# Three-pass products that wait for each operand part at the pass that reads it, with another start order and flattened weight layouts

### What is the reference?

```python
# x (2,512,128); cond_8 (2,8); FF = 512; 16 heads of 64; 8 experts, top 2
def reference(x, cond_8, ...):
    x = x + attn(cond(x, cond_8, ...), ...)
    x = x + ffn(cond2(x, cond_8, weight, mask, bias), ...)   # 512 rows: batch 0 of x
...
# cond: top-2 of softmax(router_logits) per batch; a shared MLP and the chosen ones:
#   out += w_e * (gelu_tanh(x @ gate_e) * (x @ up_e)) @ down_e
# attn: q,k,v = x @ Wq,Wk,Wv; random-feature attention:
def _softmax_kernel_feats(data, proj, is_query):
    dn = 1.0 / jnp.sqrt(jnp.sqrt(jnp.float32(data.shape[-1])))
    ratio = 1.0 / jnp.sqrt(jnp.float32(proj.shape[0]))
    data_dash = jnp.einsum('bnhd,md->bnhm', data * dn, proj)
    diag = jnp.sum(jnp.square(data), axis=-1, keepdims=True) * (dn * dn) / 2.0
    if is_query:
        mx = jnp.max(data_dash, axis=-1, keepdims=True)
    else:
        mx = jnp.max(data_dash)
    return ratio * (jnp.exp(data_dash - diag - mx) + EPS_KERN)
#   kv = kf^T v; num = qf kv; den = qf sum(kf); out1 = LN(x + (num/den) Wo)
#   out = LN(out1 + elu(out1 @ W1 + b1) @ W2 + b2)
# cond2: x @ (sum_g y_g * weight_g * mask)^T + bias
# ffn: per token 2 of 8 experts: w * gelu(x @ w1_e) @ w2_e, scattered back, plus bias
```

### Which lines change?

`mm3` now runs high x high first, then low x high, then high x low, and takes the semaphores of the two low parts as arguments, waited for just before the pass that reads them. The first pass waits for the high parts only; waits that cannot be new within a weight block are left out. The router's logits move to the head of ScalarE's DMA queue, ahead of one 128-column piece each of the gate and up weights (256 columns before); the remaining columns go to the SyncE queue behind the first half of x. Down weights, second-layer weights and the fold operands are laid out on the host so that each partition reads one contiguous run. The lists of steps of all four engines are reordered; `fold_vo` 0 stands after `c_in` 6 and `c_out` 3 instead of after `c_in` 8 and `c_out` 5.

```diff
--- before.py
+++ after.py
@@ -75,47 +75,48 @@
 
 ORDER = {
     "tensor": """
-        c_in 0-3, c_out 0, c_in 4, c_out 1-2, c_in 5-6, c_out 3-4, c_in 7, c_out 5, c_in 8, fold_vo 0-1, c_out 6,
-        c_in 9, fold_vo 2, c_out 7, c_in 10-11, fold_vo 3, c_out 8-9, c_in 12-13, c_out 10-11, c_in 14, c_out 12,
-        fold_m 0, c_in 15-16, c_out 13-14, c_in 17-18, c_out 15-16, fold_m 1, c_in 19-20, c_out 17-18, c_in 21-22,
-        c_out 19, y_tok 0, c_in 23, c_out 20-21, fold_m 2-3, c_out 22-23, k_proj 0-7, k_max 0, y_tok 1, k_max 1,
-        q_proj 0-3, ks 0, g 0, kvo 0, q_tr 0, q_proj 4, q_tr 1, attn 0, q_tr 2, attn 1, q_tr 3, attn 2, ks 1, attn 3,
-        g 1, ln_norm 0, w1 0-3, q_tr 4, q_proj 5, w2 0-3, q_proj 6, ln_norm 1, q_proj 7, c2 0, f_in 0-1, kvo 1,
-        f_in 2-3, f_out 0, f_in 4, f_out 1-2, q_tr 5, f_in 5-6, f_out 3-4, q_tr 6, f_in 7, attn 4-5, f_out 5, q_tr 7,
-        f_out 6-7, attn 6, f_in 8, attn 7, f_in 9-10, f_out 8, f_in 11-12, f_out 9-11, f_in 13-14, f_out 12, ln_norm 2,
-        f_in 15-16, w1 4-5, f_in 17-18, f_out 13-14, w1 6-7, f_out 15-16, f_in 19-20, f_out 17, f_in 21-22, f_out 18,
-        w2 4, f_out 19-21, f_in 23-24, f_out 22, f_in 25, w2 5-6, f_in 26, f_out 23, w2 7, f_out 24, f_in 27-28,
-        f_out 25, f_in 29, f_out 26, f_in 30-31, f_out 27, ln_norm 3, f_out 28-31""",
+        c_in 0-2, c_out 0, c_in 3, c_out 1, c_in 4, c_out 2, c_in 5, c_out 3, c_in 6, fold_vo 0, c_out 4, c_in 7-8,
+        c_out 5, c_in 9, c_out 6-7, c_in 10-11, fold_vo 1, c_out 8-9, c_in 12-13, c_out 10, fold_vo 2, c_out 11,
+        c_in 14-15, c_out 12-13, fold_m 0, c_in 16, c_out 14, c_in 17, fold_vo 3, c_in 18, c_out 15, c_in 19, fold_m 1,
+        c_out 16-17, c_in 20-21, c_out 18-19, c_in 22-23, c_out 20, y_tok 0, c_out 21-23, k_proj 0-3, fold_m 2-3,
+        k_proj 4-7, k_max 0, y_tok 1, k_max 1, q_proj 0-3, ks 0, g 0, kvo 0, q_tr 0, q_proj 4, q_tr 1, attn 0, q_tr 2,
+        attn 1, q_tr 3, attn 2, ks 1, attn 3, g 1, ln_norm 0, w1 0-3, q_tr 4, q_proj 5, w2 0-3, q_proj 6, ln_norm 1,
+        q_proj 7, c2 0, f_in 0-1, kvo 1, f_in 2-3, f_out 0, f_in 4, f_out 1, f_in 5, f_out 2-3, f_in 6-7, f_out 4-5,
+        q_tr 5, f_in 8-9, f_out 6-9, f_in 10, q_tr 6, f_in 11, attn 4-5, q_tr 7, attn 6-7, f_in 12-13, f_out 10-11,
+        f_in 14, f_out 12-13, f_in 15, f_out 14, f_in 16, ln_norm 2, f_out 15, f_in 17-18, f_out 16, f_in 19, w1 4,
+        f_in 20, f_out 17, f_in 21, w1 5-7, f_in 22, f_out 18-21, f_in 23, w2 4-7, f_out 22, f_in 24-25, f_out 23,
+        f_in 26, f_out 24, f_in 27, f_out 25, f_in 28-29, ln_norm 3, f_out 26, f_in 30-31, f_out 27-31""",
     "scalar": """
-        router 0, c_in 0, w_split 0-1, c_in 1, h_split 0, d_split 0, h_split 1, c_in 2, h_split 2, d_split 1, c_in 3-4,
-        h_split 3-4, w_split 2, c_in 5-6, w_split 3, h_split 5-6, c_in 7, h_split 7, fold_vo 0, c_in 8, h_split 8,
...
-        q_tr 6-7, w_split 18, f_in 8, w_split 19-20, f_in 9-16, w1 4-5, elu 4-5, f_in 17, w1 6-7, f_in 18-20, elu 6,
-        f_in 21-22, w_split 21, f_in 23-24, elu 7, f_in 25-31""",
+        router 0, c_in 0, w_split 0, d_split 0, w_split 1, h_split 0, c_in 1, h_split 1, c_in 2, h_split 2, d_split 1,
+        c_in 3, h_split 3, c_in 4, h_split 4, w_split 2-3, c_in 5-6, h_split 5-6, c_in 7, h_split 7, c_in 8, w_split 4,
...
+        q_tr 0, q_proj 4, q_tr 1-2, k_exp 7, q_tr 3, q_exp 4, g 1, w1 0-1, elu 0, w1 2-3, elu 1-3, q_proj 5, q_exp 5,
+        w_split 14-16, q_proj 6-7, q_exp 6, f_in 0, q_tr 4, w_split 17, f_in 1-2, kvo 1, f_in 3-7, w_split 18-20,
+        q_tr 5, f_in 8-9, q_exp 7, f_in 10, q_tr 6, f_in 11, q_tr 7, f_in 12-19, w1 4, f_in 20-21, w1 5-6, elu 4-5,
+        w1 7, elu 6-7, w_split 21, f_in 22-23, exp_table 0, f_in 24-31""",
     "vector": """
-        x_split 0, router 0, route 0, c_in 0, w_split 0, c_in 1, h_split 0-1, c_in 2, x_split 1, h_split 2, c_in 3-4,
-        h_split 3-4, c_in 5-6, h_split 5-6, c_in 7, x_bias 0, h_split 7, c_in 8, h_split 8, c_in 9, h_split 9, c_in 10,
...
+        router 0, route 0, x_split 0, w_split 0, c_in 0, h_split 0, c_in 1, h_split 1, c_in 2, x_split 1, h_split 2,
+        c_in 3, h_split 3, c_in 4, h_split 4, c_in 5-6, h_split 5-6, c_in 7, h_split 7, c_in 8-9, h_split 8-9,
+        c_in 10-11, h_split 10, moe_coef 0, h_split 11, c_in 12, c2_acc 0, c_in 13, c2_acc 1, h_split 12-13, c_in 14,
...
@@ -424,6 +425,10 @@
 
             return (s_m, folded.index(key) + 1) if key in folded else split_done(loaded.index(key))
 
+        def high_ready(key):
+
+            return (s_mh, folded.index(key) + 1) if key in folded else (s_wh, loaded.index(key) + 1)
+
         def by_vector(m):
 
             return m == 0 or m >= FIRST_EXPERT
@@ -490,15 +495,12 @@
                 if n >= DRING:
                     sp.wait_ge(*second_read(n - DRING))
                 dst, arrived, _ = second(n)
-                sp.dma_start(dst.rearrange("p (c d) -> p c d", c=C), src).then_inc(arrived, 16)
-
-            def rows(w):
-                return w.rearrange("(c p) d -> p c d", p=P)
+                sp.dma_start(dst, src).then_inc(arrived, 16)
 
             sp.dma_start(xT[:, 0:S], t["xT"][:, 0:S]).then_inc(d_x[0], 16)
-
-            sp.dma_start(lg[:, :, :], t["cond_8"].rearrange("(o b) e -> o b e", o=1).broadcast_to([P, B, E])).then_inc(d_lg, 16)
-            load_second(0, rows(t["shared_down"]))
+            sp.dma_start(stage[0][:, P:FF], t["gate_rest"]).then_inc(d_st[0], 16)
+            sp.dma_start(stage[1][:, P:FF], t["up_rest"]).then_inc(d_st[1], 16)
+            load_second(0, t["shared_down"])
             sp.dma_start(xT[:, S:N], t["xT"][:, S:N]).then_inc(d_x[1], 16)
 
             sp.wait_ge(s_rti, B)
@@ -508,30 +510,28 @@
                 sel = bass.DynSlice(chosen[q - 1], 1)
                 load(2 * q, t["skill_gate"][sel].rearrange("o p f -> (o p) f"))
                 load(2 * q + 1, t["skill_up"][sel].rearrange("o p f -> (o p) f"))
-                load_second(q, t["skill_down"][sel].rearrange("o (c p) h -> p (o c) h", p=P))
+                load_second(q, t["skill_down"][sel].rearrange("o p f -> (o p) f"))
 
             load_mlp(1)
             sp.wait_ge(s_bd, 1)
             for i in range(2):
                 sp.dma_start(projbd[i * DH:(i + 1) * DH, i * M:(i + 1) * M], t["projT"]).then_inc(d_fold, 16)
-            sp.dma_start(wvT, t["wvT"].rearrange("(a p) d -> p a d", p=DH)).then_inc(d_fold, 16)
-            sp.dma_start(wo, t["wo"].rearrange("(a p) d -> p a d", p=DH)).then_inc(d_fold, 16)
-            sp.dma_start(wqT, t["wqT"].rearrange("(a p) d -> p a d", p=P)).then_inc(d_fold, 16)
-            sp.dma_start(wkT, t["wkT"].rearrange("(a p) d -> p a d", p=P)).then_inc(d_fold, 16)
+            for w, name in ((wvT, "wvT"), (wo, "wo"), (wqT, "wqT"), (wkT, "wkT")):
+                sp.dma_start(w.rearrange("p a d -> p (a d)"), t[name]).then_inc(d_fold, 16)
             sp.dma_start(vec[:, :], t["vec"]).then_inc(d_vec, 16)
             sp.dma_start(mix, t["moe_idx"].rearrange("(o s) k -> o s k", o=1).broadcast_to([E, S, TOPK])).then_inc(d_moe, 16)
             sp.dma_start(mw, t["moe_w"].rearrange("(o s) k -> o s k", o=1).broadcast_to([E, S, TOPK])).then_inc(d_moe, 16)
             sp.dma_start(c2w, t["c2wT"]).then_inc(d_c2, 16)
             sp.dma_start(c2m[:, :], t["c2mT"]).then_inc(d_c2, 16)
             sp.dma_start(w1[:, :], t["W1"]).then_inc(d_w12, 16)
-            sp.dma_start(w2[:, :, :], rows(t["W2"])).then_inc(d_w12, 16)
+            sp.dma_start(w2.rearrange("p c d -> p (c d)"), t["W2"]).then_inc(d_w12, 16)
             for q in range(2, MLPS):
                 load_mlp(q)
             for m in range(2 * MLPS, FIRST_EXPERT):
                 kind, u = loaded[m]
                 load(m, t[kind][:, u * HALF:(u + 1) * HALF])
             for e in range(DRING - 1):
-                load_second(MLPS + e, rows(t["moe_w2"][e]))
+                load_second(MLPS + e, t["moe_w2"][e])
 
             sp.wait_ge(s_ce, 1)
             sp.dma_start(t["ce"], cet).then_inc(d_cet, 16)
@@ -631,10 +631,9 @@
             def fn(out, in_, f, **k):
                 return nc.scalar.activation(out, in_, f, **k)
 
-            act.dma_start(stage[0][:, 0:RAW * P], t["shared_gate"][:, 0:RAW * P]).then_inc(d_g0, 16)
-            act.dma_start(stage[1][:, 0:RAW * P], t["shared_up"][:, 0:RAW * P]).then_inc(d_u0, 16)
-            act.dma_start(stage[0][:, RAW * P:FF], t["shared_gate"][:, RAW * P:FF]).then_inc(d_st[0], 16)
-            act.dma_start(stage[1][:, RAW * P:FF], t["shared_up"][:, RAW * P:FF]).then_inc(d_st[1], 16)
+            act.dma_start(lg[:, :, :], t["cond_8"].rearrange("(o b) e -> o b e", o=1).broadcast_to([P, B, E])).then_inc(d_lg, 16)
+            act.dma_start(stage[0][:, 0:P], t["gate_first"]).then_inc(d_g0, 16)
+            act.dma_start(stage[1][:, 0:P], t["up_first"]).then_inc(d_u0, 16)
             for name, i in steps("scalar"):
                 if name == "router":
                     act.wait_ge(s_rts, 1)
@@ -747,11 +746,15 @@
```

(114 more changed lines are left out.)

### What does the profiler show before the change?

The page is one execution under the profiler, slowest core; times in us unless marked ns, Lnnn a source line. Parts: engine busy times, 40 slices in busy tenths (PEclk is TensorE's granted clock), DMA queues, the critical chain, the costliest instruction groups (busy, mean ns, idle before and its releaser), DMA issues.

```text
span 234.4 us, 3319 instructions
## 1 busy us (share of the span) xinstructions
PE 219.8 (94%) x1053; PEld 161.5 (69%) x1053; DVE 166.8 (71%) x338; ACT 147.1 (63%) x239; POOL 104.4 (45%) x79
## 2 busy tenths in 40 slices
PE   7799999999999997799899989967999999999995
PEld 5378778888888885664679635954678856576763
DVE  2786455588789995779699866879959374264565
ACT  2965477678546547988873128568794445986540
POOL 2324039165306996599999750318750042000010
PEclk9999999999999999999999999999999999999999
DMA  4499994510000000000530119100010101010002
GB/s 144 133 221 236 307 290 111 160 46 5 0 0 0 3 0 0 1 3 3 224 134 3 34 22 325 60 0 0 0 46 5 45 0 45 3 45 0 0 3 90
DMA packets 16961, 16.07 MB, mean 69 GB/s; under 512 B 1304, under 2 KB 13592, under 8 KB 16816
## 3 DMA queue, kind: packets, MB, share of 16 engines
q1 hardware_dynamic: 16368, 15.34, 22.6%
q10 hardware_dynamic: 576, 0.52, 0.6%
HBM read 15.32 MB, written 0.54 MB: 68 GB/s over the span
## 4 chain that ended last, share of the span: by engine, by line
PE 72%; POOL 9%; DMA 6%; DVE 4%; SPq 3%; issue 3%; ACT 1%; ACTq 0%; POOLq 0%
PE bank L752 14%; PE bank L754 13%; PE bank L753 13%; PE bank L955 10%; DMA kf<-in_wkT 4%; PE bank L898 4%; POOL prod L610 3%; PE bank L919 3%; PE bank L911 3%; POOL kfs L596 3%; PE bank L863 3%; PE bank L758 3%; POOL qf L602 2%; DMA lg<-in_cond 2%; PE bank L804 2%
## 5 line engine op out<-in xcount | busy, mean ns | idle before, releaser
L752 PE MATMUL bank<-xy,wring 128*128 128x512 f32 x76 | 35.5, 467 | 3.0 <-DVE xy L1163 1.7
L632 ACT ACTIVATE hs<-bank 128x512 f32<-128x512 f32 x32 | 18.8, 598 | 18.5 <-PE bank L754 16.8
L754 PE MATMUL bank<-xy,wring 128*128 128x512 f32 x76 | 29.9, 393 | 0.0
L753 PE MATMUL bank<-xy,wring 128*128 128x512 f32 x76 | 29.7, 391 | 0.0
L572 POOL TENSOR_TENSOR wring<-fbuf,wring 128x512 fp32r<-128x512 f32 x13 | 16.8, 1295 | 28.0 <-ACT wring L632 28.0
L632 ACT ACTIVATE sq<-bank 128x512 f32<-128x512 f32 x32 | 19.2, 600 | 15.5 <-PE bank L754 15.2
L632 ACT ACTIVATE qf<-bank 128x512 f32<-128x512 f32 x40 | 23.9, 598 | 7.9 <-PE bank L754 6.7
L752 PE MATMUL bank<-wring,xy 128*128 128x512 f32 x64 | 25.8, 404 | 1.8 <-ACT sq L632 1.8
L955 PE MATMUL bank<-hs,dring 128*128 128x512 f32 x56 | 27.1, 592 | 0.0
L754 PE MATMUL bank<-wring,xy 128*128 128x512 f32 x64 | 25.0, 391 | 0.0
L753 PE MATMUL bank<-wring,xy 128*128 128x512 f32 x64 | 25.0, 390 | 0.0
(11 more groups left out here) (145 smaller groups left out, 484.4 us busy)
## 6 DMA issues: line engine op xcount, KB each, us to landing
dring<-in_moe_w SPq DMA_DIRECT2D x8, 256.0 KB, 3.1
kf<-ce_scratch SPq DMA_DIRECT2D x1, 2048.0 KB, 7.0
kf<-in_moe_w SPq DMA_DIRECT2D x8, 256.0 KB, 4.6
fbuf<-in_skill_gate SPq DMA_DIRECT2D x4, 256.0 KB, 6.9
fbuf<-in_skill_up SPq DMA_DIRECT2D x4, 256.0 KB, 6.9
dring<-in_skill_down SPq DMA_DIRECT2D x4, 256.0 KB, 7.2
xT<-in_xT SPq DMA_DIRECT2D x2, 256.0 KB, 4.6
kf<-in_wvT SPq DMA_DIRECT2D x1, 512.0 KB, 5.7
```

What stands on the lines that cost most here:

```text
L632: return nc.scalar.activation(out, in_, f, **k)
L752: mm(out, lhs(1), rhs(0), start=start, stop=False)
L753: mm(out, lhs(0), rhs(1), start=False, stop=False)
L754: return mm(out, lhs(0), rhs(0), start=False, stop=stop)
```

### What were the times without the change?

| | before |
|---|---|
| time, median of 3 (lowest to highest) | 237.26 us (236.28 to 239.87) |
| profiled execution: its own time, its span | 236.25 us, 234.4 us |
| TensorE busy | 219.8 us (94%), 1053 matmul records |
| VectorE, ScalarE, GpSimd busy | 166.8, 147.1, 104.4 us |
| granted TensorE clock | 9 tenths or more in all 40 slices |
| DMA, the first seven slices of 5.86 us | 144, 133, 221, 236, 307, 290, 111 GB/s |
| DMA, whole span | 16961 packets, 16.07 MB, 13592 of them under 2 KB |

### What happened to the run time?

The edit cost 1.4% of the run time.

The changed kernel took 240.92 us (median of 10, 239.48 to 244.56) against 237.77 us for the kernel before in the same set; the ratio is 1.0143, 95% interval [1.0099, 1.0188]. The prediction was 234.7 us. The profiled execution of the changed kernel took 241.62 us with a span of 239.8 us, 5.4 us more than the span before. That pair exaggerates the difference of the medians: the execution profiled before ran with a mean clock of 0.999, this one with 0.985.

What follows compares the result with a forecast made beforehand. TensorE was taken to bound the kernel, busy for 219.8 of 234.4 us, leaving only idle time to win. The sum was 237.3 - 2.0 (start) - 0.4 + 0.6 (fold) - 0.8 (passes) = 234.7 us, between 232.0 and 237.8.

Steps and rivals of the forecast that it cites:

- The start: Kernel start: logits at a queue's head land near 3.7 us, so table load and first gelu come 2.0 us earlier.
- The fold: First fold: TensorE arrives near 18.5 us, operands land near 19 us at 300 GB/s; costs 0.6 us, gives back 0.4.
- The prediction's way to a slower kernel: First fold: operands land near 23 us, TensorE stands 4.5 us with nothing behind to make up for it; 238.6 us.
- The passes: First expert product: of its 1.7 us wait, high part first removes 0.8 us; later waits for other low parts bring nothing.

### Why was the prediction wrong?

The prediction forecast 234.7 us, 1.1% less; the kernel became 1.4% slower (240.92 us against 237.77 us, ratio 1.0143 [1.0099, 1.0188]). The main cause is three placements, none of them the new passes: the router's logits ahead of the first weights in one DMA queue, the first fold ahead of the landing of its operands, and the exponential's table load behind the maximum of the keys. With all three undone and everything else of the change kept, the kernel took 236.29 us, a ratio of 1.0002 [0.9976, 1.0028] to the kernel before. In the profiles the first two account for 4.0 us and the third for 1.2 us of the 5.4 us by which the span grew.

The start. The prediction took 2.0 us off, on the estimate, drawn from no row, that logits at the head of a queue land near 3.7 us. This step failed, and in sign. They were read at 5.55 us (5.61 us before), and the first gate weights, now behind them, let TensorE begin at 6.18 us instead of 4.14 us. The up product of chunk 2, with which its steady run begins, came at 12.61 us instead of 11.13 us. In the first 4 us ScalarE's queue moved 119 packets with 0.01 MB in them; with the logits on the other queue it moved 246, TensorE began at 4.14 us and the router read its logits at 4.59 us. Cutting the first piece from 256 to 128 columns halved its bytes, not its packets, which are one for each partition. The Trainium skill, "DMA: Bandwidth & Descriptors", section "Queues, rings and completion order", says that an engine's descriptors of one queue are consumed in ring order; by that rule the weights wait for the logits, and the traces agree. Why 64-byte packets that all read the same row went so slowly is not shown by any run.

The fold. The prediction had its operands land near 19 us, 2 us from an earlier start of the loads and the rest from 300 GB/s. They landed at 22.9 us, against 25.05 us before. The first chosen weights were issued at 9.50 us (9.57 us before), since the router was no earlier. The flat layouts and their shorter issues put the last fold operand's issue 0.85 us earlier (14.00 us against 14.85 us) and its transfer 1.3 us shorter (8.9 us against 10.2 us). An earlier start would not have been enough: with the logits' load alone put back those loads were issued 0.96 us earlier, and the operands landed at 22.8 us all the same (at 22.3 us with the fold put back too). The larger error is the rate: from 12 to 22.9 us the DMA engines were busy for 0.98 of the time in the changed kernel and moved 256 GB/s in all, 233 GB/s with the logits' load put back, and not only these operands. TensorE, though itself late, stood for 1.15 us instead of the forecast 0.6 us.

The clock was not in the sum at all. After that wait the granted clock fell: 0.83, 0.50 and 0.83 of full in the three stretches from 22.9 to 29 us (0.50 is the lower level, 1.2 GHz), and passes stood 0.43 us apart instead of 0.23 us. By an estimate from these rows that lost 1.7 us (0.17 of 2.1 us, 0.50 of 2.0 us and 0.17 of 2.0 us), more than the wait itself. In the kernel before, with 0.4 us of waiting at the same fold, the clock stayed at 1.00.

The two were not additive, which the sum assumed. Start and fold together cost 4.0 us up to the maximum of the keys. Undoing the start alone gave back 0.1 us of it, because TensorE then waited 3.0 us for the same operands; the fold alone gave back 2.0 us; both gave back 4.1 us. In time, the kernel took 241.05 us with the start alone undone, 239.45 us with the fold alone and 237.96 us with both, against 236.61 us for the kernel before. The prediction's way to a slower kernel, operands near 23 us, named the right landing and put its price at 238.6 us; it kept the 2.0 us of the start, priced the wait at 4.5 us without the clock, and had nothing behind the fold.

The table. The prediction left all behind the maximum of the keys as it was and passed over `exp_table` 0, one element's exponential that the new list moves from ahead of the keys' exponentials to the expert part. It loads the table in idle time. Before, that load stood at 88.84 us, ahead of the maximum. The changed kernel's page shows what ScalarE did instead:

```profile
L632 ACT ACT_TABLE_LOAD x10 | 12.8, 1283 | 5.1 <-DVE nkmx L1066 2.8
```

The line gives count, busy time and mean, then the idle time ahead of the group and what ended most of it: 2.8 us of waiting for the maximum, and only then a load. It ran from 95.66 us, when the maximum was there, and TensorE, which needs ScalarE's squares two products later, reached the sums of keys late: the stretch from the transpose of the maximum to these sums took 15.21 us instead of 13.97 us. With the fold alone put back it was again 15.21 us, at the full clock, so these 1.24 us do not come from the clock. With start and fold both put back it was 16.40 us, the other 1.19 us beside a granted clock of 0.72 from 94 to 100 us. With `exp_table` 0 put back as well it fell to 13.94 us (13.97 us before), with the full clock, and the ratio to the kernel before went from 1.0054 to 1.0002, about 1.2 us. Executions with a mean clock of 0.993 or less were 6 of 10 without the early load and none of 10 with it; but they were 3 of 12 with the new passes alone, which have the early load too, so how much of the clock is the load's doing stays open. The Trainium skill, "ScalarE: Activation LUTs", section "What ACT_TABLE_LOAD costs", gives 1283 ns for the load and about 1380 ns more for a drain. The trace agrees with the first number (1283 ns) and shows no second one: the exponential starts 1.29 us after the load does.

The passes. TensorE did not wait for low parts in steady run, and only the first expert product gained, 0.78 us against the forecast 0.8 us: this much came as forecast. The step that failed is to count a wait shortened on TensorE as time won at the end. With the new passes alone on the kernel before the ratio is 1.0014 [0.9983, 1.0044], which leaves out a gain of 0.8 us. Why it is lost is shown only in part. In the profile of that kernel, the slowest of its twelve executions, the expert part (from the first expert product to the end) took 1.35 us more; 0.9 us of it was a wait for one VectorE instruction, which took 3.44 us where it began 0.02 us behind a GpSimd one, and 1.22 us in a run with the same lists and passes where both began together. With the old lists, the new start and the new layouts the expert part took 72.77 us, 0.27 us more than before, so 0.5 us of the 0.78 us was kept there. In the changed kernel it took 1.27 us more, so some 1.0 us of this depends on the lists. Which steps in them cost it was not tried and stays open.

### What carries over to other kernels?

A load of few bytes can be dear at the head of a queue: 8 KB in 128 packets held the weights behind it back by 2.0 us here. Put such a broadcast where nothing urgent stands behind it. Move a product that waits for a transfer only after reading when the transfer lands, and count the slower clock behind the wait as well as the wait. A step that seems to compute nothing may be there to load a table in idle time.

### What did the runs show of the hardware that was not expected?

The same idle time of 1.47 us ahead of the queries' products was followed by a full clock (1.00, 2.4 GHz) in one execution and by half of it (0.50, 1.2 GHz) for 3 us in another. A mean clock of 0.993 or less, which does not tell where the clock fell, was seen in 5 of 42 executions of the kernel before, in 11 of 12 of the changed kernel and in 0 of 10 with all three placements undone. The Trainium skill, "TensorE: Matmul & The Clock Gate", section "What's actually happening", says that the clock monitor runs freely, without regard to the kernel's start; an outcome that differs between executions of one kernel agrees with that. So one profile does not price a wait on TensorE.

Two instructions of VectorE and GpSimd on 128x1024 fp32 tiles that begin together do not run beside each other at their usual pace. Where GpSimd's began at 173.00 us and VectorE's at 173.02 us, they took 2.37 and 3.44 us; where both began at 173.52 us, 3.44 and 1.22 us. So 0.02 us decided whether VectorE was late by 2.2 us or GpSimd by 1.1 us.

The granted clock in the rows is 1.00 from 4 to 12 us in the changed kernel, but its first fp32 products there went at half the pace: their weight loads started 0.85 us apart until 10.61 us and 0.44 us apart behind it.

```profile
8.91 0.34 PEld L784 LDWEIGHTS bank<-xT,fbuf 128*128 128x128 f32 x1 [0.52 <-issue]
...
9.76 0.34 PEld L784 LDWEIGHTS bank<-xT,fbuf 128*128 128x128 f32 x1 [0.52 <-issue]
...
10.61 0.20 PEld L786 LDWEIGHTS bank<-xT,fbuf 128*128 128x128 f32 x1 [0.52 <-issue]
...
11.06 0.19 PEld L786 LDWEIGHTS bank<-xT,fbuf 128*128 128x128 f32 x1 [0.24 <-issue]
```
